# Softmax reciprocals repeated along 32 columns on VectorE and turned as two full tiles

## The chip, the cores and the metric

The kernel runs on one core of a Trainium2 chip. The metric is the device time of one execution in microseconds (us), and the time of a version is the median of several executions. TensorE is called PE below, VectorE DVE, ScalarE ACT, GpSimd POOL and SyncE SP.

## The reference

A layer of cross attention and a feed-forward layer with a sparse side path, for 8 batches of 512 tokens, 512 features and 16 heads of 32, all in fp32:

```python
x = x + xattn(layernorm(x), ctx, ctx, mask, bias, ...)
x = x + ffn(layernorm(x), ...)

# xattn
scores = einsum('bhqd,bhkd->bhqk', q, k) / sqrt(32)
scores = where(mask == 0, -1e9, scores) + bias
probs  = softmax(scores, axis=-1)
out    = einsum('bhqk,bhkd->bhqd', probs, v)
return out.reshape(B, S, D) @ Wo.T + bo
```

The softmax divides each row of exponentials by its sum. The change concerns only how that division reaches the output.

## The kernel before

The program has three parts: `project` (projections of queries, keys and values, mask tiles, splitting of the weights), `attend` (attention) and `blend` (output projection and feed-forward). Each is a block of its own with a program per engine, and the next begins when all engines have ended the one before. The change lies wholly in `attend`.

`attend` handles 32 groups, a group being one batch and four heads (`HG` = 4). They run in 8 rounds (`ROUNDS`) of 4 groups. A group has four **steps** of 128 queries, so a round has 16 steps, j = 0 to 15, and the stage has 128. One step has four tiles, one for each head, of 128 queries by 512 keys. Two steps, an even j and the odd one after it, make a **half** of 256 queries; there are 64 halves. The order on every engine is written out by hand, and semaphores with counts hold the engines together.

For each tile of a step:

- POOL subtracts bias from mask tile into `t_s` (line 706). It may run up to four steps ahead, since `t_s` has four buffers. In steps 1, 3, 5, 7, 9 and 11 of a round (`DVE_NBM`) DVE does the fourth tile's subtraction itself, on the scores in PSUM (`take_bias`, line 814).
- PE multiplies queries and keys into `ps_s` (line 739). The four products of a step start only when DVE has taken all four score tiles of the step before (`summed`).
- DVE adds scores and `t_s` and takes the row minimum in the same instruction (`row_min`, line 829).
- ACT takes the exponential and writes the sum of every row to `total` (line 880).
- One step later PE turns the exponentials with four transposes a tile (`turn`, line 750). ACT copies tiles 0 and 2 out of PSUM (line 867), DVE tiles 1 and 3 (`keep`, line 836). Tiles 0 and 2 share a PSUM bank, so the third tile is turned only when ACT has copied the first.
- PE multiplies with the values into `ps_o` (`weigh`, line 764), four heads side by side in strips of 32 partitions.

For each half:

- In the even step after the half, DVE takes the reciprocal of its 8 sums a partition (line 849: two steps by four heads). It stands behind that step's four `row_min` and two `keep`, and ahead of the `y` product of an older half (line 856) and of the next step's first `row_min`.
- In the odd step that follows, between the second and the third `turn`, PE brings these columns into rows (`spread`, line 768): for each of 2 steps and 4 heads a product of the head's one column, read 32 times, with the identity, into a strip of 32 partitions of `ps_s`. In the trace each of these 8 fp32 products is two weight loads and two matmuls, so 16 pairs. `spread` waits for the reciprocal and for the step's first `row_min`, whose scores lie in the same bank.
- ACT copies the result to `r_rows` (line 886), and DVE multiplies the finished half with it (`y`, line 856). SP stores `y`.

SP's queue loads queries, keys, values and mask tiles a round ahead. When every second round ends, POOL's own queue loads the next heads' bias tiles (line 693) between its subtractions.

Of the kernel before, what the change touches and what calls it, by code (L numbers as in the profile page):

```python
# [17 lines left out]
P = 128  # L18
# [10 lines left out]
DK = D // H  # L29
NT = S // P  # L30
NC = D // P
HG = P // DK
# [492 lines left out]
def attend(nc, ident, bias, q_d, k_d, v_d, pos_d, att_d, x, wo_d, bo, rawU, rawV, kept, ahead):  # L525
# [8 lines left out]
    NN = 4  # L534
# [4 lines left out]
    with ExitStack() as ctx:  # L539
# [10 lines left out]
        t_s = sb("t_s", [P, NN, HG, S])  # L550
        nmax = sb("nmax", [P, NN, HG])
        pT = sb("pT", [P, 2, HG, NT, HALF])
        total = sb("total", [P, 2, 2, HG])
        rinv = sb("rinv", [P, 2, 2, HG])
        r_rows = sb("r_rows", [P, 2, HALF])
        y = sb("y", [P, 2, S])

# [166 lines left out]
        @block.tensor  # L724
        def _(pe):
            pe.sem_inc(turned, NN * HG)

            def step(g, j, more):
                if more:
                    b, qt = j // GQ, j % GQ  # L730
                    if qt == 0:
                        pe.wait_ge(qk_in[b], 32 * g + 32)
                    if at := lagged(g, j, 1):
                        pe.wait_ge(summed, tiles(at) + HG)
                    if at := half_end(g, j, 3):
                        pe.wait_ge(rows_kept, half(at) + 1)
                    for i in range(HG):
                        rows = slice(i * DK, (i + 1) * DK)
                        pe.matmul(ps_s[:, i, :], q[rows, b, qt * P:(qt + 1) * P], k[rows, b, :],  # L739
                                  start=True, stop=True).then_inc(scored, 1)  # L740
                def turn(at, i):
                    if i == 0:
                        need(pe, kept_act, 2 * quad(at))
                    elif i == 2:
                        pe.wait_ge(kept_act, 2 * quad(at) + 1)
                    else:
                        need(pe, kept_dve, 2 * quad(at) - 2 + (i + 1) // 2)
                    pe.wait_ge(exped, tiles(at) + i + 1)
                    for kt in range(NT):
                        last = pe.transpose(ps_t[:, BANK[i], kt * P:(kt + 1) * P],  # L750
                                            t_s[:, at[1] % NN, i, kt * P:(kt + 1) * P], ident[:, :])
                    last.then_inc(turned, 1)

                def weigh(at, kt):
                    b, h = at[1] // GQ, at[1] % GQ // 2
                    if kt == 0:
                        if h == 0:
                            pe.wait_ge(v_in[b], 16 * at[0] + 16)
                        need(pe, y_done, half(at))
                        pe.wait_ge(kept_dve, 2 * quad(at) + 2)  # L760
                        pe.wait_ge(kept_act, 2 * quad(at) + 2)
                    for i in range(HG):
                        rows = slice(i * DK, (i + 1) * DK)
                        last = pe.matmul(ps_o[rows, :], v[:, b, kt, rows],  # L764
                                         pT[:, h, i, kt, :], start=kt == 0, stop=kt == NT - 1)
                    last.then_inc(weighed, 1)

                def spread(at):
                    pe.wait_ge(inverted, half(at) + 1)
                    pe.wait_ge(summed, tiles((g, j)) + 1 if more else TR * ROUNDS)  # L770
                    for n in range(2):
                        for i in range(HG):
                            last = pe.matmul(ps_s[i * DK:(i + 1) * DK, 0, n * P:(n + 1) * P],
                                             rinv[:, at[1] // 2 % 2, n, i:i + 1].broadcast_to([P, DK]),
                                             ident[:, :], start=True, stop=True)
                    last.then_inc(rows_turned, 1)

                at = lagged(g, j, 1)
                if at:
                    turn(at, 0)  # L780
                    turn(at, 1)
                if ended := half_end(g, j, 2):
                    spread(ended)
                if older := half_end(g, j, 3):
                    weigh(older, 2)
                if at:
                    turn(at, 2)
                    turn(at, 3)
                if ended:
                    weigh(ended, 0)  # L790
                    weigh(ended, 1)
                if older:
                    weigh(older, 3)

            walk(pe, step, 3)
# [12 lines left out]
        @block.vector  # L808
        def _(dve):
            def take_bias(g, j):  # L810
                b, qt, i = j // GQ, j % GQ, HG - 1
                if b == 0:
                    wait_bias(dve, g // (B // NG), qt)
                dve.tensor_tensor(out=ps_s[:, i:i + 1, :], in0=ps_s[:, i:i + 1, :], in1=bias_rows(i, i + 1, qt), op=ALU.subtract) \
                    .then_inc(nbm_dve, 1)
                dve.wait_ge(pos_in[b], 16 * g + 16)
                dve.wait_ge(turned, tiles((g, j)) + i + 1)
                dve.wait_ge(nbm_dve, count(nbm_by_dve, (g, j), i))

            def row_min(g, j, i):  # L820
                dve.wait_ge(scored, tiles((g, j)) + i + 1)
                if nbm_by_dve(j, i):
                    take_bias(g, j)
                    added = pos_rows(j // GQ, j % GQ, j % GQ + 1)
                else:
                    dve.wait_ge(nbm_pool, count(lambda j, i: not nbm_by_dve(j, i), (g, j), i))
                    added = t_s[:, j % NN, i:i + 1, :]
                gate(dve, passed)
                dve.tensor_tensor_reduce(t_s[:, j % NN, i:i + 1, :], ps_s[:, i:i + 1, :], added, 1.0, 3.0e38,  # L829
                                         ALU.add, ALU.min, nmax[:, j % NN, i:i + 1]).then_inc(summed, 1)  # L830

            def keep(at, i):
                dve.wait_ge(turned, HG * NN + tiles(at) + i + 1)
                half_free(dve, at)
                dst, src = keep_tile(at, i)
                dve.tensor_copy(dst, src).then_inc(kept_dve, 1)  # L836

            def step(g, j, more):
                if more:
                    for i in range(HG):  # L840
                        row_min(g, j, i)
                if at := lagged(g, j, 1):
                    keep(at, 1)
                    keep(at, 3)
                if at := half_end(g, j, 1):
                    p = at[1] // 2 % 2
                    dve.wait_ge(exped, tiles(at) + HG)
                    need(dve, rows_turned, half(at) - 1)
                    dve.reciprocal(rinv[:, p, :, :], total[:, p, :, :]).then_inc(inverted, 1)
                if at := half_end(g, j, 3):  # L850
                    p, h = at[1] // GQ % 2, at[1] % GQ // 2
                    dve.wait_ge(weighed, NT * (half(at) + 1))
                    dve.wait_ge(rows_kept, half(at) + 1)
                    if h == 0:
                        dve.wait_ge(y_out[p], 16 * (NG // 2 * at[0] + at[1] // GQ // 2) + 16)
                    dve.tensor_tensor(out=y[:, p, h * HALF:(h + 1) * HALF], in0=ps_o[:, :], in1=r_rows[:, at[1] // 2 % 2, :],
                                      op=ALU.mult).then_inc(y_done, 1)

            walk(dve, step, 3)

        @block.scalar
        def _(act):
# [6 lines left out]
            def step(g, j, more):  # L869
# [3 lines left out]
                for i in range(HG):  # L873
                    if i == 2 and at:
                        keep(at, 2)
                    if more:
                        act.wait_ge(summed, tiles((g, j)) + i + 1)
                        if j % 2 == 0 and i == 0:
                            need(act, inverted, half((g, j)) - 1)
                        act.activation(t_s[:, j % NN, i, :], t_s[:, j % NN, i, :], ACT.Exp, scale=-1.0,  # L880
                                       bias=nmax[:, j % NN, i:i + 1], accum_out=total[:, j // 2 % 2, j % 2, i:i + 1]) \
                            .then_inc(exped, 1)
                    if i == 0 and (ended := half_end(g, j, 2)):
                        act.wait_ge(rows_turned, half(ended) + 1)
                        need(act, y_done, half(ended) - 1)
                        act.activation(r_rows[:, ended[1] // 2 % 2, :], ps_s[:, 0, 0:HALF], ACT.Copy) \
                            .then_inc(rows_kept, 1)
# [708 lines left out]
```

## Time and profile before

| | us |
|---|---|
| median of 3 runs (1870.19 to 1871.78) | 1870.3 |
| the profiled execution's own time | 1870.34 |
| its span, first to last instruction | 1868.5 |
| `attend` within it, first score product to the start of `blend` | about 312 to 916.6 |
| busy over the span: PE | 1817.4 (97%) |
| DVE | 1044.4 (56%) |
| ACT | 797.2 (43%) |
| POOL | 876.1 (47%) |

The busy shares are means over three parts that are built differently; only the stretch from 312 to 916.6 us contains the lines of the change. A busy PE is not PE at its peak: matmuls are pipelined and their ends are modelled, so starts are the better measure there. In the chain of waits, "issue" is time in which an engine waited for nothing that the profile shows.

### The profile page before, as it was taken

What the parts mean: (1) busy time and instruction counts of PE and PEld (TensorE: products, weight loads), DVE (VectorE), ACT (ScalarE), POOL (GpSimd) and SP (SyncE); (2) the same over time, 40 slices, a digit from 0 to 9 for tenths busy, and PEclk for the clock granted to TensorE, in tenths of its full rate; (3) what the DMA queues carried; (4) which work ended last, traced back from release to release, by engine and by line L of the source; (5) the groups of instructions that cost most, each with busy time, mean ns of one, the idle gap of its engine ahead of it and who ended that gap; (6) DMA issues with size and microseconds to landing.
All of it is one profiled execution on the core that took longest, in us unless ns stands there. A gap on an engine that the chain in (4) does not pass through costs nothing.

```text
span 1868.5 us, 31638 instructions
## 1 busy us (share of the span) xinstructions
PE 1817.4 (97%) x11736; PEld 1357.8 (73%) x11736; DVE 1044.4 (56%) x2431; ACT 797.2 (43%) x1750; POOL 876.1 (47%) x702
## 2 busy tenths in 40 slices
PE   6999998999999999999899999999999999999999
PEld 5888886555555555555587888888888888888887
DVE  5555554998999899899764423334233342333311
ACT  3222222888888888888522312213122121221210
POOL 1211113999999999999432132231322313223121
PEclk9999998999999999999999999999999999999999
DMA  8888888635434433541334453554535545355453
GB/s 295 296 295 311 313 312 305 246 128 181 137 112 173 144 117 131 187 136 47 105 136 141 167 193 118 193 185 169 192 116 193 186 169 192 115 191 187 149 187 130
DMA packets 198153, 340.12 MB, mean 182 GB/s; under 512 B 10609, under 2 KB 52209, under 8 KB 197489
## 3 DMA queue, kind: packets, MB, share of 16 engines
q1 hardware_dynamic: 194736, 325.50, 50.5%
q0 software_dynamic: 3264, 12.58, 1.9%
q8 instruction: 96, 1.57, 0.3%
q14 instruction: 57, 0.46, 0.1%
HBM read 268.84 MB, written 69.21 MB: 181 GB/s over the span
## 4 chain that ended last, share of the span: by engine, by line
PE 49%; DVE 1%; ACT 0%; issue 0%; DVEq 0%
PE n_ps_h L1493 18%; PE n_ps_y L1514 18%; PE n_ps_m L1417 9%; PE n_ps_y L1417 3%; PE n_ps_m L1411 1%; DVE k_x L1263 0%; DVE h_bias L1182 0%; DVE k_x L1118 0%; PE n_ps_y L1411 0%; PE n_ps_h L1466 0%; PE n_ps_h L1469 0%; DVE h_k L1191 0%; DVE n_stats L1121 0%; DVE h_q L1205 0%; ACT L1373 0%
## 5 line engine op out<-in xcount | busy, mean ns | idle before, releaser
L1090 POOL TENSOR_TENSOR n_g_l<-h_pos,n_g_h 128x512 fp32r<-128x512 f32 x128 | 175.3, 1370 | 609.4 <-DVE n_g_h L1271 609.4
L880 ACT ACTIVATE a_t_s<-a_t_s,a_nmax 128x512 f32<-128x512 f32 x512 | 364.3, 715 | 16.1 <-DVE a_nmax L829 15.9
L1493 PE MATMUL n_ps_h<-n_zT_h,n_w 128*128 128x512 f32 x1024 | 337.9, 391 | 0.0
L829 DVE CUSTOM_DVE_ANT_0 a_t_s<-a_ps_s,a_t_s 128x512 f32<-128x512 f32 x464 | 295.3, 687 | 45.8 <-PE a_ps_s L739 28.6
L750 PEld LDWEIGHTS a_ps_t<-ident,a_t_s 128*128 128x128 f32 x2048 | 221.2, 142 | 136.7 <-issue 108.8
L706 POOL TENSOR_TENSOR a_t_s<-a_pos,a_bias_t 128x512 f32<-128x512 f32 x256 | 317.8, 1271 | 0.2
L1514 PE MATMUL n_ps_y<-n_w,n_g_h 128*128 128x512 f32 x1024 | 316.6, 390 | 0.0
L1373 ACT ACTIVATE h_pos<-n_ps_h 128x512 f32<-128x512 f32 x128 | 75.5, 597 | 522.0 <-PE n_ps_h L1493 521.9
L750 PE MATMUL a_ps_t<-ident,a_t_s 128*128 128x128 f32 x2048 | 281.5, 281 | 0.3 <-ACT a_pT L867 0.3
L1271 DVE CAST n_g_h<-h_pos 128x512 fp32r<-128x512 f32 x128 | 54.4, 427 | 388.4 <-ACT h_pos L1373 388.4
L1493 PEld LDWEIGHTS n_ps_h<-n_zT_h,n_w 128*128 128x128 f32 x1024 | 192.9, 188 | 39.9
L1514 PEld LDWEIGHTS n_ps_y<-n_w,n_g_h 128*128 128x128 f32 x1024 | 191.2, 188 | 38.9
L1493 PE MATMUL n_ps_h<-n_zT_l,n_w 128*128 128x512 f32 x512 | 199.7, 390 | 0.0
L1514 PE MATMUL n_ps_y<-n_w,n_g_l 128*128 128x512 f32 x512 | 199.3, 389 | 0.0
L867 ACT ACTIVATE a_pT<-a_ps_t 128x512 f32<-128x512 f32 x256 | 151.6, 592 | 75.5 <-PE a_ps_t L750 75.4
L836 DVE COPY a_pT<-a_ps_t 128x512 f32<-128x512 f32 x256 | 164.3, 683 | 1.8 <-PE a_ps_t L750 1.8
L739 PE MATMUL a_ps_s<-h_k,h_q 32*128 32x512 f32 x1024 | 146.9, 643 | 17.8 <-DVE a_nmax L829 10.8
L764 PE MATMUL a_ps_o<-a_pT,a_v 128*32 128x256 f32 x2048 | 149.9, 388 | 0.0
L343 POOL TENSOR_TENSOR p_wf_l<-p_wf,p_wf_h 128x2048 fp32r<-128x2048 f32 x8 | 37.0, 4628 | 185.9 <-ACT p_wf_h L463 185.9
L706 POOL TENSOR_TENSOR a_t_s<-a_pos,h_bias 128x512 f32<-128x512 f32 x96 | 119.6, 1270 | 0.0
L1493 PEld LDWEIGHTS n_ps_h<-n_zT_l,n_w 128*128 128x128 f32 x512 | 96.6, 189 | 19.8
L1514 PEld LDWEIGHTS n_ps_y<-n_w,n_g_l 128*128 128x128 f32 x512 | 96.1, 188 | 20.1
(181 smaller groups left out, 2662.9 us busy)
## 6 DMA issues: line engine op xcount, KB each, us to landing
n_w<-wf_d SPq DMA_DIRECT2D x256, 512.0 KB, 4.0
a_pos<-pos_d SPq DMA_DIRECT2D x24, 1024.0 KB, 6.3
a_bias_t<-in_bias POOLq DMA_DIRECT2D x9, 1024.0 KB, 6.8
p_x_raw<-in_x SPq DMA_DIRECT2D x8, 1024.0 KB, 10.2
p_m_raw<-in_mask SPq DMA_DIRECT2D x8, 1024.0 KB, 12.8
k_d<-p_k_s SPq DMA_DIRECT2D x8, 1024.0 KB, 12.2
pos_d<-p_pos SPq DMA_DIRECT2D x8, 1024.0 KB, 10.5
v_d<-p_v_s SPq DMA_DIRECT2D x32, 256.0 KB, 5.3
```

Of the source, the lines that this page charges most:

```text
L706: pool.tensor_tensor(out=t_s[:, j % NN, i:i + 1, :], in0=pos_rows(b, qt, qt + 1), in1=bias_rows(i, i + 1, qt), op=ALU.subtract).then_inc(n ...
L739: pe.matmul(ps_s[:, i, :], q[rows, b, qt * P:(qt + 1) * P], k[rows, b, :], start=True, stop=True).then_inc(scored, 1)
L750: last = pe.transpose(ps_t[:, BANK[i], kt * P:(kt + 1) * P], t_s[:, at[1] % NN, i, kt * P:(kt + 1) * P], ident[:, :])
L764: last = pe.matmul(ps_o[rows, :], v[:, b, kt, rows], pT[:, h, i, kt, :], start=kt == 0, stop=kt == NT - 1)
L829: dve.tensor_tensor_reduce(t_s[:, j % NN, i:i + 1, :], ps_s[:, i:i + 1, :], added, 1.0, 3.0e38, ALU.add, ALU.min, nmax[:, j % NN, i:i + 1] ...
L836: dve.tensor_copy(dst, src).then_inc(kept_dve, 1)
L867: act.activation(dst, src, ACT.Copy).then_inc(kept_act, 1)
L880: act.activation(t_s[:, j % NN, i, :], t_s[:, j % NN, i, :], ACT.Exp, scale=-1.0, bias=nmax[:, j % NN, i:i + 1], accum_out=total[:, j // 2 ...
L1090: pool.tensor_tensor(out=g_l[:, f % NG, :], in0=g_f[:, f % NG, :], in1=g_h[:, f % NG, :].bitcast(F32), op=ALU.subtract).then_inc(g_low, 1)
L1417: last = pe.matmul(dst, stationary, moving, start=start and n == 0, stop=stop and n == len(passes) - 1)
L1493: last = pe.matmul(ps_h[:, f % 2, :], stationary, moving, start=i == 0, stop=i == len(passes) - 1)
L1514: last = pe.matmul(ps_y[:, t, :], gs[i], w2[:, f % NW, j, :], start=f == 0 and m == 0, stop=f == NF - 1 and m == 2)
```

## The change

The reciprocal now reads each sum 32 times and writes 32 equal columns for each head, 256 elements a partition in place of 8. PE then turns each of the two steps' 128 columns as one full transpose of 128 by 128, in place of the four small products. `total` only gets a last axis of length 1. Nothing moves to another place in any engine's order; the mask tiles and their buffers are as they were.

```diff
-        total = sb("total", [P, 2, 2, HG])
-        rinv = sb("rinv", [P, 2, 2, HG])
+        total = sb("total", [P, 2, 2, HG, 1])
+        r_cols = sb("r_cols", [P, 2, 2, HG, DK])
...
                     for n in range(2):
-                        for i in range(HG):
-                            last = pe.matmul(ps_s[i * DK:(i + 1) * DK, 0, n * P:(n + 1) * P],
-                                             rinv[:, at[1] // 2 % 2, n, i:i + 1].broadcast_to([P, DK]),
-                                             ident[:, :], start=True, stop=True)
+                        last = pe.transpose(ps_s[:, 0, n * P:(n + 1) * P],
+                                            r_cols[:, at[1] // 2 % 2, n, :, :].rearrange("p h k -> p (h k)"), ident[:, :])
                     last.then_inc(rows_turned, 1)
...
-                    dve.reciprocal(rinv[:, p, :, :], total[:, p, :, :]).then_inc(inverted, 1)
+                    dve.reciprocal(r_cols[:, p, :, :, :], total[:, p, :, :, :].broadcast_to([P, 2, HG, DK])) \
+                        .then_inc(inverted, 1)
...
-                                       bias=nmax[:, j % NN, i:i + 1], accum_out=total[:, j // 2 % 2, j % 2, i:i + 1]) \
+                                       bias=nmax[:, j % NN, i:i + 1], accum_out=total[:, j // 2 % 2, j % 2, i, :]) \
```

## Rows read from the trace of the kernel before

**Rows 1.** Busy time of each engine in one stretch, 312 to 910 us (columns named first).

```profile
core 0: us, PE busy (x) PEld busy (x) DVE busy (x) ACT busy (x) POOL busy (x), PEclk, DMA share, GB/s
312.00:910.00 598.00, 580.23 (x6087) 333.48 (x6088) 537.14 (x1452) 516.57 (x1343) 588.92 (x480) 0.99 0.42 145
```

**Rows 2.** Waits, 310 to 920 us: total us, times, longest us.

```profile
PEld a_ps_s L739 <- DVE a_nmax L829: 50.3, 88, 5.7
...
DVE a_t_s L829 <- POOL a_t_s L706: 5.2, 11, 3.1
```

**Rows 3.** Timeline, step 5 of a round: start us, us, engine, line [idle before <-releaser].

```profile
635.72 1.14 PE L739 MATMUL a_ps_s<-h_k,h_q 32*128 32x512 f32 x8
...
636.42 0.19 DVE L849 RECIPROCAL a_rinv<-a_total 128x8 f32<-128x8 f32 x1
636.53 0.37 DVE L856 TENSOR_TENSOR a_y<-a_ps_o,a_r_rows 128x256 f32<-128x256 f32 x1
...
637.05 0.69 DVE L829 CUSTOM_DVE_ANT_0 a_t_s<-a_ps_s,a_t_s 128x512 f32<-128x512 f32 x1 [0.15 <-PE a_ps_s L739]
...
639.88 0.69 DVE L829 CUSTOM_DVE_ANT_0 a_t_s<-a_ps_s,a_pos 128x512 f32<-128x512 f32 x1 [0.29 <-DVE a_ps_s L814]
...
640.63 1.14 PE L739 MATMUL a_ps_s<-h_k,h_q 32*128 32x512 f32 x8
```

**Rows 4.** Timeline, DVE, step 1 of a round, where scores were ready early.

```profile
617.79 0.37 DVE L856 TENSOR_TENSOR a_y<-a_ps_o,a_r_rows 128x256 f32<-128x256 f32 x1
618.07 0.68 DVE L829 CUSTOM_DVE_ANT_0 a_t_s<-a_ps_s,a_t_s 128x512 f32<-128x512 f32 x1
```

**Rows 5.** Timeline, step 13 of a round up to the next step's first row minimum.

```profile
672.50 1.14 PE L739 MATMUL a_ps_s<-h_k,h_q 32*128 32x512 f32 x8
...
673.84 0.69 DVE L829 CUSTOM_DVE_ANT_0 a_t_s<-a_ps_s,a_t_s 128x512 f32<-128x512 f32 x1 [0.15 <-POOL a_t_s L706]
674.27 0.60 ACT L867 ACTIVATE a_pT<-a_ps_t 128x512 f32<-128x512 f32 x1 [0.36 <-PE a_ps_t L750]
...
674.65 0.40 PEld L773 LDWEIGHTS a_ps_s<-ident,a_rinv 128*32 128x32 f32 x16 [0.23 <-issue]
...
675.26 0.86 PEld L750 LDWEIGHTS a_ps_t<-ident,a_t_s 128*128 128x128 f32 x8 [0.20 <-issue]
...
678.62 0.69 DVE L829 CUSTOM_DVE_ANT_0 a_t_s<-a_ps_s,a_t_s 128x512 f32<-128x512 f32 x1 [1.05 <-PE a_ps_s L739]
```

**Rows 6.** Timeline, step 14, an even one without `spread`: first copy, third turn.

```profile
603.92 0.60 ACT L867 ACTIVATE a_pT<-a_ps_t 128x512 f32<-128x512 f32 x1 [0.62 <-PE a_ps_t L750]
...
604.82 0.86 PEld L750 LDWEIGHTS a_ps_t<-ident,a_t_s 128*128 128x128 f32 x8 [0.41 <-ACT a_pT L867]
```

**Rows 7.** Groups of DVE instructions: busy us, mean ns of one | idle before.

```profile
L849 DVE RECIPROCAL a_rinv<-a_total 128x8 f32<-128x8 f32 x64 | 12.3, 192 | 0.0
...
L1110 DVE TENSOR_TENSOR n_zT_l<-k_az,n_zT_h 128x512 fp32r<-128x512 f32 x4 | 2.5, 684 | 3.2 <-ACT n_zT_h L1343 3.2
...
L1247 DVE TENSOR_TENSOR h_q<-h_q,h_pos 128x256 f32<-128x256 f32 x4 | 1.4, 414 | 0.0
...
L1228 DVE TENSOR_SCALAR h_q<-h_pos,n_g_c 128x256 f32<-128x256 f32 x4 | 1.1, 346 | 0.0
...
L1217 DVE RECIPROCAL n_nrm_r<-n_nrm 128x4 f32<-128x4 f32 x1 | 0.2, 177 | 0.0
L1215 DVE TENSOR_SCALAR n_nrm<-n_nrm_s 128x4 f32<-128x4 f32 x1 | 0.2, 152 | 0.0
```

**Rows 8.** Timeline, the end of the stage and the first instruction of `blend`.

```profile
910.99 0.19 DVE L849 RECIPROCAL a_rinv<-a_total 128x8 f32<-128x8 f32 x1
...
911.24 0.38 PEld L773 LDWEIGHTS a_ps_s<-ident,a_rinv 128*32 128x32 f32 x16 [0.80 <-DVE a_rinv L849]
...
911.59 1.53 PEld L764 LDWEIGHTS a_ps_o<-a_pT,a_v 128*32 128x32 f32 x32
...
916.63 2.19 ACT L1343 ACTIVATE n_zT_h<-k_az 128x512 fp32r<-128x512 f32 x4 [4.29 <-PEq L539]
```

## The prediction
> **What bounds the kernel now.** I read the busy time by stretch first. In the attention stage POOL works 588.92 of 598 us and DVE 537.14 [rows 1]. A chain that long on POOL says that its subtractions set the pace, and that DVE has a tenth of its time to spare. The waits correct this picture: PE waits 50.3 us for DVE's row minima, while DVE waits for POOL only 11 times, 5.2 us in all [rows 2]. DVE therefore runs behind POOL nearly everywhere and catches up with it only at a few places. Between them PE and DVE form a loop of their own, and what lengthens that loop comes out at the end of the stage, as soon as the catching up fails. The last two rounds never catch up: no bias loads hold POOL there, and the stage ends with DVE, PE and the store of `y` [rows 8].
>
> The timeline shows the loop. In step 5 the score products start at 635.72; DVE takes the reciprocal, the `y` product and then, after 0.15 us of waiting for the scores, the first row minimum at 637.05. The fourth row minimum starts at 639.88 and lasts 0.69, until 640.57, and at 640.63 the next score products start [rows 3]. So from the first row minimum of such a step to the next step's products there is nothing but DVE: whatever makes that row minimum later makes the next step later by the same amount. Steps 1 to 11 (odd) of a round are of this kind, 6 in each of 8 rounds.
>
> How late may the reciprocal end without harm? The row minimum starts 0.52 us after the `y` product started (637.05 - 636.53) [rows 3]. Where scores were ready early it started 0.28 after it (618.07 - 617.79) [rows 4]. The difference, 0.24 us, is the slack ahead of the odd step.
>
> **What the change does on PE.** It takes away 16 pairs of weight load and matmul a half and adds two transposes. In step 13, where DVE waits for PE (1.05 us ahead of the next row minimum), `spread` begins at 674.65 and the third turn at 675.26, 0.61 us later [rows 5]. Eight transposes load in 0.86 us, 0.11 each [rows 5], so two take 0.21, and 0.40 us of PE time goes at each half, 64 x 0.40 = 26 us in all. Almost none of it reaches the path. The start stays: the first row minimum ends at 673.84 + 0.69 = 674.53, and `spread` follows 0.12 later, as it must, since the bank is shared. The end is covered too: the third turn needs ACT's first copy. In an even step, without any `spread`, it comes 0.90 us after that copy's start (604.82 - 603.92) and waits for ACT [rows 6]; in step 13 it comes 0.99 after (675.26 - 674.27) [rows 5]. I take 0.09 us for steps 13 and 15, two a round, 16 in all, and nothing for the others, where DVE ends the step. The bounds are 0 and 0.40.
>
> **What it does on DVE.** Each of 64 reciprocals goes from 8 to 256 elements. No row shows one of that size, so I bound it. From below: one of 8 elements takes 192 ns, and two 128x256 instructions take 346 and 414 [rows 7]; a product of two tensors goes from 414 to 684 ns between 256 and 512 elements, 1.05 ns an element, and at that rate the reciprocal would take 192 + 248 x 1.05 = 452. From above: reciprocals do not look like other instructions. One of 4 elements takes 177 ns, so four more cost 15 ns, 3.75 each; and just in front of it an instruction on the same four elements takes 152, so the reciprocal's four cost 25 ns more, 6.25 each [rows 7]. These are small differences of single rows, but both say several times 1.05. I take the middle of the two, 5.0 ns an element: 192 + 248 x 5.0 = 1432 ns, 1.24 us more than now. The range goes from 452 ns (346 at the least) to 192 + 248 x 6.25 = 1742.
>
> **The sum**, with 1.24 us more:
>
> - Odd steps 3 to 11 of the first round and 1 to 11 of the others, 47: 1.24 - 0.24 = 1.00 us each, +47.0. PE's gain is hidden there.
> - Steps 13 and 15, 16 in all: the first row minimum ends 1.00 later, so the third turn comes at 674.53 + 1.00 + 0.12 + 0.21 = 675.86 in the place of 675.26, +0.60 each, +9.6. Here the late reciprocal uses up what PE gained.
> - The last reciprocal stands bare: `spread` waits for it (0.80 us), and only then come the last products with the values (0.35 us after `spread` began) [rows 8]. Two transposes and the change of form behind them take about as long: +1.2.
> - What DVE waited for POOL, 5.2 us [rows 2], falls away, since DVE is now always behind: -5.2.
> - `project` and `blend` are untouched, and no queue or DMA is.
>
> Together +52.6 us on the profiled execution's 1870.34, which is at the median of the runs (1870.3): **1923 us**. With 3.75 ns an element (1122 ns, +0.93) the same sum gives 47 x 0.69 + 16 x 0.29 + 0.9 - 5.2 = +33, 1903 us; with 6.25 (+1.55) it gives 61.6 + 14.6 + 1.5 - 5.2 = +72, 1943. So the forecast's own range is 1900 to 1946.
>
> **Rivals.** *The reciprocal streams like a product, and nothing moves.* At 452 ns it ends 0.26 later, 0.02 past the slack. The last two rounds, 12 steps of the first kind and 4 of the second, give 12 x 0.02 - 4 x 0.09 = -0.1, the end +0.26, and earlier rounds are absorbed where DVE catches up with POOL: 1870.5 us. For it speaks that all other DVE rows of 256 elements lie between 346 and 484; against it the two small reciprocals. It decides at about 630 ns: 0.20 past the slack makes 12 x 0.20 = 2.4 in the last two rounds, 0.4 at the end, and about 1 that earlier rounds no longer absorb, 0.2% together. This is the case on the side of no change. The Trainium skill would support it: "Vector Engine (DVE) Microarchitecture Reference", section 5.2, gives built-in one- and two-source operations 1.0417 ns a column and about 75 ns fixed; no run here shows this for a reciprocal.
>
> *A reciprocal passes eight times over each element.* At eight times 1.05 ns it takes 192 + 248 x 8.4 = 2275 ns, +2.08: 47 x 1.84 + 16 x 1.44 + 2.1 - 5.2 = +106, 1977 us. Against it: at that rate four elements more would cost 34 ns, and the rows differ by 15. The Trainium skill would support it: "VectorE: DVE Perf Modes", the section on the fixed hardware budget, says that the reciprocal runs an iterative divide with a repeat count of 8. The trace agrees in direction, not in size.
>
> *PE's 0.40 us comes out whole, and the reciprocal hides.* If ACT's copy were no limit, 4 steps of the last two rounds would give 1.6 us, and at most all 16 give 6.4, 1864 us at the best. Rows 5 and 6 speak against it, and so does the loop on DVE.
>
> **Chances.** Forecast 0.57, streaming 0.29, eight passes 0.10, PE's gain whole 0.04. The runs of before lie within 0.1%, so 0.2%, 3.7 us, is about what can be told from no change. Faster by more needs the last rival: 0.03. Within 0.2% is the streaming case with a little of the others: 0.29. Slower: 0.68. The range reaches down to the streaming case and up to 6.25 ns an element, and leaves the eight passes out: 1869.5 to 1946 us.
>
> **What would show it.** Right: reciprocals of 1.1 to 1.75 us at line 847; the first row minimum of odd steps no longer waiting for PE's scores; POOL waiting for `turned`, which it hardly does now, so that its share of the stage falls; PE with 128 transposes where 1024 pairs were, and longer waits for `a_nmax`; `blend` unchanged. Wrong: a reciprocal under 630 ns, with POOL still busy 98% of the stage and the time at 1870; or reciprocals as long as forecast and the time unmoved, which would mean that the loop is not closed through the odd steps' first row minimum.

## The result, and the profile after

The changed kernel takes **1943.14 us** (median of 4 runs, 1942.02 to 1943.98) against 1870.24 for the kernel before (4 runs, 1870.11 to 1871.78): a ratio of **1.0387 [1.0369, 1.0405]**, 72.9 us more. The forecast was slower, 1923 us, with a range up to 1946: direction and mechanism hold, the size lies at the upper end. The profiled execution spans 1941.7 us.

The first thing to look up is the price that no row showed before. The group of the reciprocal (group of DVE instructions: busy us, mean ns of one | idle before):

```profile
L847 DVE RECIPROCAL a_r_cols<-a_total 128x256 f32<-128x256 f32 x64 | 111.5, 1743 | 0.0
```

It was 192 ns for 8 elements [rows 7], so the 248 added elements cost 1743 - 192 = 1551 ns, **6.25 ns each**. The working value was 5.0, the upper bound 6.25.

The stretch of the attention stage, read as [rows 1] was (us, busy time of each engine, granted clock, DMA share, GB/s):

```profile
core 0: us, PE busy (x) PEld busy (x) DVE busy (x) ACT busy (x) POOL busy (x), PEclk, DMA share, GB/s
312.00:980.00 668.00, 554.58 (x5190) 320.63 (x5190) 626.28 (x1451) 521.67 (x1340) 592.76 (x480) 0.99 0.39 130
```

POOL fell from 98% of the stretch (588.92 of 598) to 89% (592.76 of 668), and DVE rose from 90% (537.14) to 94%. The stretch is longer because the stage is: 604 us from the first score product to the start of `blend` before, 677 now. The waits of the stage name the same turn (total us, times, longest us):

```profile
PEld a_ps_s L772 <- DVE a_r_cols L847: 98.7, 64, 2.4
...
PE a_ps_s L772 <- DVE a_nmax L827: 83.4, 63, 1.3
...
POOL a_t_s L706 <- PE a_ps_t L750: 57.4, 74, 1.5
```

`spread` now waits for DVE at every one of 64 halves, and POOL waits 57.4 us for `turned` (PE's transposes free its buffers). DVE's own waits for POOL fell from 11 times and 5.2 us [rows 2] to 3 times and 3.5 us. In both kernels 3.1 us of that are one wait, for the first tile of the stage (timelines, before and after):

```profile
314.15 0.69 DVE L829 CUSTOM_DVE_ANT_0 a_t_s<-a_ps_s,a_t_s 128x512 f32<-128x512 f32 x1 [3.09 <-POOL a_t_s L706]
```

```profile
314.79 0.69 DVE L827 CUSTOM_DVE_ANT_0 a_t_s<-a_ps_s,a_t_s 128x512 f32<-128x512 f32 x1 [3.12 <-POOL a_t_s L706]
```

PE's own work became less: 128 pairs of load and product stand where 1024 stood, and PE's instructions over the whole program fell from 11736 to 10840, exactly those 896. In most steps it bought nothing, because PE waits there; experiment 1 shows what it bought in the others.

Step 15 of a round in the changed kernel shows the loop. It answers to [rows 3] up to the first row minimum, and to [rows 5] behind it (timeline: start us, us, engine, line, [idle before <-releaser]):

```profile
640.77 1.14 PE L739 MATMUL a_ps_s<-h_k,h_q 32*128 32x512 f32 x8
...
641.50 1.74 DVE L847 RECIPROCAL a_r_cols<-a_total 128x256 f32<-128x256 f32 x1
...
643.16 0.36 DVE L855 TENSOR_TENSOR a_y<-a_ps_o,a_r_rows 128x256 f32<-128x256 f32 x1
643.44 0.68 DVE L827 CUSTOM_DVE_ANT_0 a_t_s<-a_ps_s,a_t_s 128x512 f32<-128x512 f32 x1
...
644.24 0.20 PEld L772 LDWEIGHTS a_ps_s<-ident,a_r_cols 128*128 128x128 f32 x2 [1.54 <-DVE a_r_cols L847]
...
644.52 0.86 PEld L750 LDWEIGHTS a_ps_t<-ident,a_t_s 128*128 128x128 f32 x8
...
646.54 1.14 PE L739 MATMUL a_ps_s<-h_k,h_q 32*128 32x512 f32 x8
...
647.88 0.69 DVE L827 CUSTOM_DVE_ANT_0 a_t_s<-a_ps_s,a_t_s 128x512 f32<-128x512 f32 x1 [0.72 <-PE a_ps_s L739]
```

Reciprocal, `y` product and row minimum stand back to back, and the first row minimum starts 2.67 us behind the score products (643.44 - 640.77) and waits for nothing. Before, it started 1.33 us behind them (637.05 - 635.72) and waited 0.15 for the scores [rows 3]. The delay, 1.3 us, is that of the reciprocal less the slack. The row minimum of the next step still waits 0.72 us for PE, where it waited 1.05 in [rows 5]: at this place PE sets the end in both kernels.

From the first row minimum of one step to that of the next (worked out from starts in the two traces, in a round without stops for POOL):

| | before, us | after, us |
|---|---|---|
| even step to odd step | 4.26 to 4.29 | 5.59 |
| odd steps 1 to 11 to the next | 4.91 to 4.93 | 4.90 to 4.92 |
| steps 13, 15 to the next | 4.78 | 4.38 |
| pair with an odd step 1 to 11 | 9.17 to 9.21 | 10.49 to 10.51 |
| pair with step 13 or 15 | 9.04 to 9.07 | 9.97 |

The end of the stage answers to [rows 8]:

```profile
982.63 1.74 DVE L847 RECIPROCAL a_r_cols<-a_total 128x256 f32<-128x256 f32 x1
...
984.43 0.20 PEld L772 LDWEIGHTS a_ps_s<-ident,a_r_cols 128*128 128x128 f32 x2 [2.35 <-DVE a_r_cols L847]
...
984.79 1.45 PEld L764 LDWEIGHTS a_ps_o<-a_pT,a_v 128*32 128x32 f32 x32 [0.17 <-DVE a_y L855]
...
989.75 1.67 ACT L1342 ACTIVATE n_zT_h<-k_az 128x512 fp32r<-128x512 f32 x3 [4.46 <-PEq L539]
```

`spread` waits 2.35 us for the last reciprocal, where it waited 0.80. `blend` starts at 989.75 in place of 916.63, 73.1 us later, which is all of the difference: `blend` itself takes as long as it did. The stage accounts for 72.5 of it (676.5 us after 604.0, from the first score product on); 0.6 lies ahead of the stage.

### The profile page after: what moved, and what is told of

Same layout as the page of the kernel before. It is cut to its first block and busy times, and to the rows that moved or that the text cites. A ratio compares the mean times of both kernels' runs of the same rounds, so it can differ in the third digit from the quotient of the medians.

```text
span 1941.7 us, 29846 instructions
## 1 busy us (share of the span) xinstructions
PE 1793.3 (92%) x10840; PEld 1345.6 (69%) x10840; DVE 1135.5 (58%) x2431; ACT 803.1 (41%) x1750; POOL 880.0 (45%) x702
## 5 line engine op out<-in xcount | busy, mean ns | idle before, releaser
L706 POOL TENSOR_TENSOR a_t_s<-a_pos,a_bias_t 128x512 f32<-128x512 f32 x256 | 319.7, 1283 | 45.9 <-PE a_ps_t L750 44.0
L847 DVE RECIPROCAL a_r_cols<-a_total 128x256 f32<-128x256 f32 x64 | 111.5, 1743 | 0.0
```

What stands on the lines that cost most here:

```text
L706: pool.tensor_tensor(out=t_s[:, j % NN, i:i + 1, :], in0=pos_rows(b, qt, qt + 1), in1=bias_rows(i, i + 1, qt), op=ALU.subtract).then_inc(n ...
```

## The experiments

The theory: each reciprocal costs DVE 6.25 ns an element whatever else runs; what of it exceeds the slack of the odd steps goes round the loop of PE and DVE once a half; PE's shorter `spread` shows only in steps 13 and 15. Rivals: the wide tile or its repeated read makes the reciprocal long; PE's new transposes carry part of the loss; POOL does.

**1. The long reciprocal with the old products.** DVE writes the 256 elements, PE keeps its 16 small pairs and reads the first column of each head.

```diff
+                    dve.reciprocal(r_cols[:, p, :, :, :], total[:, p, :, :, :].broadcast_to([P, 2, HG, DK])) \
...
-                                             rinv[:, at[1] // 2 % 2, n, i:i + 1].broadcast_to([P, DK]),
+                                             r_cols[:, at[1] // 2 % 2, n, i, 0:1].broadcast_to([P, DK]),
```

> Half of the change: the reciprocal of 256 elements stays, PE goes back to the eight small products a half. Loop theory (the reciprocal's end delays the odd step's first row minimum): the reciprocal takes 1.74 us as in the changed kernel, 1.55 more than before, 1.32 past the slack of 0.24. 47 x 1.32 + 16 x 1.32 (steps 13 and 15 now also keep the 0.61 us of spread) + 1.5 at the end - 5.2 of waits for POOL = +80: 1950 us, 7 more than the changed kernel. Rival (the two whole-tile turns and their wait are what costs): near the kernel before, 1870 to 1875.

Measured: 1949.87 us (4 runs), 1.0419 [1.0403, 1.0435] of before; the reciprocal 1742 ns. DVE alone makes more than the whole loss, 79.4 us (the sum of the forecast with 1.55 us and without PE's gain: 63 x 1.31 + 1.5 - 5.2 = 78.8); the change's transposes give 6.5 us of it back (79.4 - 72.9, each against the kernel before of its own series). Nearly all of that lies in steps 13 and 15, which last 4.77 us to the next row minimum here and 4.38 in the changed kernel: 16 x 0.39 = 6.2. With DVE late, ACT's first copy is long done and PE's 0.40 us comes out whole.

**2. The transposes without the long reciprocal.** DVE's reciprocal stays at 8 elements; ACT widens it, ahead of its first copy in the odd step; PE turns two tiles as in the change.

```diff
...
+                if ended := half_end(g, j, 2):
+                    p = ended[1] // 2 % 2
+                    act.wait_ge(inverted, 2 * half(ended) + 1)
+                    need(act, rows_turned, half(ended) - 1)
+                    act.activation(r_cols[:, p, :, :, :], rinv[:, p, :, :, :].broadcast_to([P, 2, HG, DK]), ACT.Copy) \
+                        .then_inc(inverted, 1)
...
```

> The other half: DVE's reciprocal has 8 elements again, ACT writes the 32 columns a head in the gap ahead of its first copy of the odd step, PE turns two whole tiles. Loop theory with ACT's copy as the cover of PE's work: at most 0.09 us in steps 13 and 15, 0.4 us in the last two rounds, and nothing if ACT's extra 0.4 us delays its first copy: 1869.5 to 1871. Rival (PE's 0.40 us a half comes out): 1864 to 1868.

Measured: 1868.47 us (11 runs) against 1870.48 (21 runs), 0.9989 [0.998, 0.9998]. That is below what I expected and at the edge of what can be told from no change. The trace tells more than the time. Step 13 of the last round, timeline:

```profile
893.44 1.14 PE L740 MATMUL a_ps_s<-h_k,h_q 32*128 32x512 f32 x8
...
894.75 0.40 ACT L874 ACTIVATE a_r_cols<-a_rinv 128x256 f32<-128x256 f32 x1
...
895.21 0.60 ACT L866 ACTIVATE a_pT<-a_ps_t 128x512 f32<-128x512 f32 x1
...
895.60 0.20 PEld L773 LDWEIGHTS a_ps_s<-ident,a_r_cols 128*128 128x128 f32 x2 [0.22 <-issue]
...
895.86 0.86 PEld L751 LDWEIGHTS a_ps_t<-ident,a_t_s 128*128 128x128 f32 x8
```

The next score products start at 897.88, so the step takes 4.44 us in place of 4.78 (893.75 to 898.53 for the same step of the kernel before): 0.34 us gained, not 0.09. The third turn starts 0.05 us after ACT's copy ends (895.21 + 0.60). In the even step of [rows 6] it started 0.30 after the copy's end; there it follows `weigh` and PE idles 0.41 before it. Here it follows transposes of its own form. So my row was the wrong neighbour: ACT's copy does cover the third turn, but only to its own end. Whether the 0.30 us of [rows 6] come from the change of form or from the idle wait is not shown. Most of the gain is lost again where DVE catches up with POOL: the last step of round 3 and the first of round 4 (counted from 0) take 5.41 and 5.89 us where the kernel before took 4.78 and 5.53. Behind the last such place, three steps gain 1.0 us together, and the end of the stage, where ACT's widening stands bare, gives 0.4 of it back (12.9 us from the last step's first row minimum to `blend`, after 12.5). From the first score product to `blend` the trace shows 602.7 us in place of 604.0.

**3 and 4. A reciprocal of other lengths, old products.** `r_cols` gets 8 or 16 columns a head instead of 32, so 64 or 128 elements a partition. PE reads the first column, as in experiment 1.

```diff
...
+        RC = 8
+        r_cols = sb("r_cols", [P, 2, 2, HG, RC])
...
+                    dve.reciprocal(r_cols[:, p, :, :, :], total[:, p, :, :, :].broadcast_to([P, 2, HG, RC])) \
...
```

> A small dose: 8 columns a head, a reciprocal of 64 elements, PE with the small products. At 6.26 ns an element it takes 0.54 us, 0.35 more than before and 0.11 past the slack. Loop theory: 16 x 0.11 in the last two rounds and 0.35 at the end, +2.1; earlier rounds mostly absorbed where DVE catches up with POOL, 0 to 1: 1872 to 1874. Rival (each added nanosecond of DVE counts, no slack): 64 x 0.35 = 22, 1892. A reciprocal with a large fixed part (not 6.26 ns an element) would show another duration.

> A middle dose: 16 columns a head, 128 elements, PE with the small products. At 6.26 ns an element 0.94 us, 0.75 more, 0.51 past the slack. Loop theory: 63 x 0.51 + 0.75 - 5.2 = +28: 1898. Rival (each added nanosecond counts): 64 x 0.75 = 48, 1918. Rival (absorbed by POOL's pace up to the last two rounds): 16 x 0.51 + 0.75 = 9, 1879.

Measured: 1872.27 us (11 runs), 1.0008 [0.9999, 1.0017], with 8 columns; 1899.05 us (4 runs), 1.015 [1.0137, 1.0164], with 16. The reciprocals, groups of DVE instructions:

```profile
L850 DVE RECIPROCAL a_r_cols<-a_total 128x64 f32<-128x64 f32 x64 | 34.7, 543 | 0.0
```

```profile
L850 DVE RECIPROCAL a_r_cols<-a_total 128x128 f32<-128x128 f32 x64 | 60.3, 942 | 0.0
```

From 8 to 64 elements (543 - 192) / 56 = 6.27 ns each, to 128 (942 - 543) / 64 = 6.23, to 256 (1743 - 942) / 128 = 6.26: a straight line. The time is not one. At 543 ns, 0.35 us more than before, 64 reciprocals hold DVE 22 us longer and the kernel 1.8 us, within the bound of no change. At 942, 0.75 us more, it loses 28.6 us; the forecast's sum gives 63 x (0.75 - 0.24) + 0.8 - 5.2 = 27.7. The interval from an even step to the odd one shows the slack by itself: it is 4.26 to 4.29 us before, 4.39 with 8 columns and 4.79 with 16, so 0.10 to 0.13 us longer for 0.35 us of reciprocal and 0.50 to 0.53 for 0.75. The first 0.24 us are free. What passes at 8 columns passes in every such step, about 63 x 0.11 = 6.9 us, and is mostly given back at the starts of rounds 2, 4 and 6, which experiments 6 and 7 look at. The forecast put the point of decision at about 630 ns, between these two.

**5. DVE copies instead.** DVE takes 8 reciprocals and widens them with a copy within SBUF; PE turns two tiles.

```diff
...
+                    dve.reciprocal(rinv[:, p, :, :, :], total[:, p, :, :, :]).then_inc(inverted, 1)
+                    dve.wait_ge(inverted, 2 * half(at) + 1)
+                    dve.tensor_copy(r_cols[:, p, :, :, :], rinv[:, p, :, :, :].broadcast_to([P, 2, HG, DK])).then_inc(inverted, 1)
...
```

> DVE takes the small reciprocal (0.19 us) and then widens it with a copy of 256 elements that reads each value 32 times; PE turns two whole tiles. Is the price the reciprocal's own, or that of writing 256 elements from repeated reads? Loop theory with a copy priced as the 346 to 452 ns of other instructions of 256 elements: some 0.35 to 0.45 more on DVE, 0.1 to 0.2 past the slack, against it 0.34 of PE in steps 13 and 15 as the run with ACT's widening showed: 1870 to 1874. Rival (repeated reads are slow): the copy takes 1.6 us and the time is near 1943. Rival: the copy and POOL's subtractions block each other, the copy then takes up to 1.3 us longer and POOL's subtractions too: 1890 to 1930. The Trainium skill, SBUF - State Buffer, section Who interferes with whom, describes such an exclusive lock for copies within SBUF.

Measured: 1915.67 us (4 runs), 1.0239 [1.0222, 1.0256]: the loop's own estimate falls, and the time lies in the range of the third rival. The copy takes 293 ns at best, 951 on average and 3716 at worst. The longest one, and what POOL did at the time (timelines of DVE and of POOL):

```profile
472.91 3.72 DVE L850 COPY a_r_cols<-a_rinv 128x256 f32<-128x256 f32 x1
```

```profile
471.53 4.94 POOL L707 TENSOR_TENSOR a_t_s<-h_pos,a_bias_t 128x512 f32<-128x512 f32 x4
```

POOL's four subtractions end at 476.47, and the copy at 476.63, 0.16 us later. It is so everywhere: 62 of the 64 copies begin while POOL subtracts, and every one of them ends 0.15 or 0.16 us after a subtraction ended, be it the first, the second or the third since it began. The last two begin when POOL has none left, and take 293 ns:

```profile
957.81 0.29 DVE L850 COPY a_r_cols<-a_rinv 128x256 f32<-128x256 f32 x1
```

POOL's subtractions are as long as ever (1284 ns in the largest group against 1283 in the changed kernel). So the copy waits for POOL, and a subtraction that has begun does not wait for the copy: the third rival holds for the copy, by up to 3.4 us and not 1.3, and not for POOL. The Trainium skill, "SBUF — State Buffer", section "Who interferes with whom", says that a VectorE copy in a two-port mode and a GpSimd instruction exclude each other and that the one that issues second blocks fully; these rows agree as far as the copy is the second. They go beyond it where a copy, begun ahead of the next subtraction or the next two, waits for these too; which mode the copy ran in no row shows. The `y` products of the same trace show no such spread (409 to 423 ns). The mean copy and the handover around it, some 0.10 us (from the reciprocal to the row minimum behind `y`), give 47 x (1.05 - 0.24) + 16 x (1.05 - 0.24 - 0.40) + 1.0 - 5.2 = 40 us by the forecast's sum, where 45.5 were measured. The trace shows where more was lost: at five places the copy held DVE so long that PE stood idle for 2.5 to 3.6 us, and there the granted clock fell. Around one of them (stretches of the stage, columns as above):

```profile
442.00:450.00 8.00, 7.62 (x75) 4.12 (x75) 7.48 (x21) 7.03 (x20) 7.66 (x8) 1.00 0.33 93
450.80:453.20 2.40, 0.00 (x0) 0.00 (x0) 2.40 (x5) 0.12 (x1) 2.07 (x4) 1.00 0.17 67
455.00:458.00 3.00, 3.00 (x21) 0.73 (x12) 1.94 (x5) 1.92 (x6) 3.00 (x3) 0.50 0.96 303
459.00:468.00 9.00, 7.11 (x74) 4.25 (x75) 8.97 (x23) 7.06 (x18) 8.66 (x9) 1.00 1.02 373
```

```profile
456.22 2.09 PE L740 MATMUL a_ps_s<-h_k,h_q 32*128 32x512 f32 x8
```

PE did nothing for 2.4 us, the clock stood at 0.50 soon after (the lower of its two levels, 1.2 GHz), and the next step's score products took 2.09 us in place of 1.14. The five odd steps there last 5.91 to 6.02 us in place of 4.92 (two) and 4.38 (three), 6.9 us together, which covers what the sum left over.

**6 and 7. The change in two of eight rounds only.** In the other rounds the reciprocal writes one column and PE makes the old products.

```diff
...
+                    if at[0] in (0, 1):
+                        dve.reciprocal(r_cols[:, p, :, :, :], total[:, p, :, :, :].broadcast_to([P, 2, HG, DK])) \
+                            .then_inc(inverted, 1)
+                    else:
+                        dve.reciprocal(r_cols[:, p, :, :, 0:1], total[:, p, :, :, :]).then_inc(inverted, 1)
...
```

> The change in rounds 0 and 1 only; the other rounds as before. Loop theory: 12 odd steps with DVE's fourth subtraction by 1.32 and 4 of steps 13 and 15 by 0.90 are 19.4, less the 5.2 us that DVE afterwards no longer waits for POOL: 1884.5. Rival (each half costs the same wherever it lies): 72.9 / 4 = 18.2, 1888.5. Rival (POOL's pace absorbs what happens early): under 1876.

> The change in rounds 6 and 7 only. Loop theory: 11 x 1.32 + 4 x 0.90 + 1.5 at the bare end = 19.6, and nothing is absorbed: 1890. Rival (each half costs the same): 18.2, 1888.5. The difference to the run with the first two rounds is the absorbed 5 us by the loop theory, none by the rival.

Measured: 1885.59 us, 1.0082 [1.0067, 1.0097], in the first two rounds, and 1890.24, 1.0107 [1.0092, 1.0122], in the last two (4 runs each, against 1870.18). The last two cost 4.65 us more than the first two. Where the difference lies is seen in the length of each round, from its first score products to those of the next (worked out from starts in the traces, us):

| round | before | first two | last two |
|---|---|---|---|
| 0 | 76.61 | 84.42 | 76.63 |
| 1 | 73.36 | 83.00 | 73.26 |
| 2 | 75.38 | 74.58 | 75.38 |
| 3 | 73.26 | 73.26 | 73.26 |
| 4 | 75.13 | 73.61 | 75.14 |
| 5 | 73.25 | 73.27 | 73.26 |
| 6 | 74.39 | 73.26 | 82.78 |

In the kernel before, rounds 2, 4 and 6 are longer than 73.26 by 2.12, 1.87 and 1.13 us, 5.1 together: there DVE catches up with POOL, which has just loaded bias. With DVE made late in the first two rounds, round 2 is 0.80 us shorter although it holds one late step itself (its first, 1.33 us: the last reciprocal of round 1 ends there), so 2.1 us of waiting went; with 1.52 and 1.13 in rounds 4 and 6 that makes 4.8. With DVE late in the last two, only round 6 has something to give. So about 5 us are absorbed, as the forecast's last term says. But they are not the waits that it names. At these places the profile names no releaser: of DVE's idle time before row minima in the stage 7.2 us, 17 times, stand as "issue" before, and 1.9 us, 4 times, in the changed kernel, all four in round 0 (waits, before and after):

```profile
DVE a_t_s L829 <- issue: 7.2, 17, 0.5
```

```profile
DVE a_t_s L827 <- issue: 1.9, 4, 0.5
```

Each of the 17 row minima starts 0.17 us after a subtraction of POOL has ended, so it is POOL that they wait for. At the start of round 4 of the kernel before, POOL's fourth subtraction ends at 615.69 and the row minimum starts at 615.86:

```profile
610.70 4.99 POOL L706 TENSOR_TENSOR a_t_s<-h_pos,h_bias 128x512 f32<-128x512 f32 x4
```

```profile
615.86 0.69 DVE L829 CUSTOM_DVE_ANT_0 a_t_s<-a_ps_s,a_t_s 128x512 f32<-128x512 f32 x1 [0.54 <-issue]
```

**8. 256 stored elements read.** `total` gets 32 columns, of which ACT's sums fill the first and a memset the others, so that the reciprocal reads 256 different places. PE keeps the old products.

```diff
...
-                    dve.reciprocal(rinv[:, p, :, :], total[:, p, :, :]).then_inc(inverted, 1)
+                    dve.reciprocal(r_cols[:, p, :, :, :], total[:, p, :, :, :]) \
+                        .then_inc(inverted, 1)
...
```

> As the run with the long reciprocal and small products, but the reciprocal reads 256 stored elements (the sums lie in one column of 32, the rest is 1.0) in place of 8 elements 32 times each. If the price is the reciprocal's own: 1.74 us again, 1950. If it is the repeated read: about 0.45 us, 1870 to 1873.

Measured: 1951.73 us, one run, and 1742 ns a reciprocal, as in experiment 1 with 1742:

```profile
L849 DVE RECIPROCAL a_r_cols<-a_total 128x256 f32<-128x256 f32 x64 | 111.5, 1742 | 0.0
```

The repeated read is not what costs, and by experiment 5, whose copy writes 256 elements in 293 ns at best, nor is the wide tile. The operation is.

**9 and 10. A way to beat both.** POOL stops DVE mainly around the end of a pair of rounds. In number 10 DVE does the fourth subtraction of step 13 too, in rounds 0, 2, 4 and 6, where step 13 has room on DVE because PE ends it; nothing else changes. Number 9 is number 2 with the same edit.

```diff
...
-        def nbm_by_dve(j, i):
-            return i == HG - 1 and j in DVE_NBM
+        def nbm_by_dve(g, j, i):
+            return i == HG - 1 and (j in DVE_NBM or j == 13 and g % 2 == 0)
...
```

> The run in which ACT widens, and in every other round (0, 2, 4, 6) DVE also does the fourth subtraction of step 13, so that POOL has 1.25 us less in every two rounds, where POOL sets the pace up to the last two. Loop theory: -1.25 x 3 on POOL's pace in the first six rounds, +0.47 for step 13 of round 6 (its 4.44 becomes 4.91), on top of the 1868.5 of the run without it: 1865.2, 0.27% under the kernel before. Rival (DVE's loop already binds everywhere): +4 x 0.47, 1870.4.

> The kernel before with the same extra subtraction on DVE and no other change. Step 13 goes from 4.78 to 4.91. Loop theory: POOL's pace in the first six rounds -1.25 in every two, but DVE's waits for POOL there were only some 1.1 to 2.2 in every two rounds, so -3.0 to -3.7 in all, +0.13: 1867. Together with the run above it tells how much of a gain comes from PE's shorter step and how much from the moved subtraction.

Measured: number 9 takes 1866.05 us (8 runs), 0.9975 [0.9965, 0.9985]; number 10 takes 1866.09 (9 runs), 0.9978 [0.9968, 0.9988], against 1870.64 (16 runs). Both are faster than either kernel of this study, by a quarter of a per cent. In number 10's profiled run 3.7 us of that lie in the stage (600.3 us from the first score product to `blend`, after 604.0); the rest lies in `blend`, where the granted clock of the kernel before falls once to 0.50 (997 to 999 us) and that of number 10 doesn't. Between them there is no difference that these runs can show, so the subtraction carries the gain and ACT's widening adds nothing visible. POOL's and DVE's busy time in the stretch of [rows 1], number 10:

```profile
312.00:910.00 598.00, 583.38 (x6144) 335.03 (x6144) 540.49 (x1459) 516.67 (x1344) 584.44 (x476) 0.99 0.43 145
```

POOL made 476 instructions there in place of 480. Where the kernel before lost time at the start of round 4 (counted from 0; steps of 5.53 and 5.51 us from row minimum to row minimum, DVE waiting between tiles), number 10 runs the same steps in 4.26 and 4.91; its rounds 2, 4 and 6 take 74.34, 73.39 and 73.56 us. The subtraction of step 13 in all eight rounds was not tried.

## Why the prediction was right, and where it was off

**The mechanism held.** "From the first row minimum of such a step to the next step's products there is nothing but DVE": the even-to-odd interval grew by 1.30 to 1.33 us and the interval behind it did not move. Experiment 1 shows that DVE's reciprocal alone does it, and experiments 3 and 4 show, with 4.39 and 4.79 us for that interval, that it begins to count at the slack.

**The step that was mis-sized is the duration of the reciprocal.** The text took "the middle of the two, 5.0 ns an element", 1432 ns; it is 1743 ns, at its upper bound of 1742. Two small rows gave 3.75 and 6.25, and they were not equally good. The 3.75 came from the difference of two reciprocals of 4 and 8 elements at two places of the program, 15 ns; on the straight line of 6.25 these four would make 25, so 10 ns of difference between places took two fifths off the rate. The 6.25 compared a reciprocal with another instruction on the same elements just ahead of it, and hit, but by luck: the 177 ns of the four elements lie 10 ns above that straight line (192 - 4 x 6.25 = 167), and the other instruction's own elements were priced at nothing. A line through two points that lie 4 elements apart doesn't reach to 256.

**The sum with the measured price.** The rows gave +1.55 us at 6.25 ns, and the text's own sum for that end was 1943 us; the runs say 1943.14. With the pairs as the steps show them, 47 by 1.31 are 61.6 and 16 by 0.91 are 14.6; with the forecast's own terms for the end, 1.5, and for POOL, -5.2, that makes +72.5, against 72.9 in the medians and 72.5 in the stage of the two traces. The slack of 0.24 is confirmed by it (1.55 - 0.24 = 1.31; the pairs grew by 1.30 to 1.32). For steps 13 and 15 the same working gives 1.31 - 0.40 = 0.91 for 0.90 to 0.93.

**PE's gain was mis-sized where DVE is not late.** "I take 0.09 us for steps 13 and 15": in experiment 2 it is 0.34. In the changed kernel this number plays no part, since there the late row minimum and not ACT sets the third turn; that the text counted PE's 0.40 there in full, as an earlier end of `spread`, was right, and experiment 1, without it, loses 6.5 us more.

**The term for POOL, -5.2 us, is right in size by luck.** Of the 11 waits of [rows 2], the first, 3.09 us, is for the stage's first tile and stays (3.12 after); nine of the other ten, 0.15 to 0.21 us each, leave their steps as long as the others; only one, 0.47 us ahead of round 2, is of the kind that falls away. Nearly all of the 5.1 us that rounds 2, 4 and 6 lost stands under "issue", which [rows 2] doesn't show. One of these places is the start of round 6, so "The last two rounds never catch up" isn't so either. What the text says of the mechanism holds: DVE's row minima now run some 14 to 15 us behind POOL's subtractions in the middle of a round, at the four steps that POOL may run ahead, and POOL waits 57.4 us.

**The rivals.** *Streaming* is excluded by the group's row, 1743 ns and not 452; its point of decision, about 630 ns, agrees with experiments 3 and 4, where 543 ns cost 1.8 us and 942 cost 28.6. What was said for it was too much, too: one group of 256 elements in the trace of before, at line 1205, takes 470 to 1546 ns, 708 on average, and so doesn't lie between 346 and 484. With this falls, for this operation, what "Vector Engine (DVE) Microarchitecture Reference", section 5.2, of the Trainium skill gives for built-in operations, about 1.04 ns a column. *Eight passes* said 2275 ns; the measured 6.25 ns an element is three quarters of it. The Trainium skill's repeat count of 8 ("VectorE: DVE Perf Modes", on the fixed hardware budget) has the right direction and no number that these runs bear out. *PE's whole gain* is not reached: with the short reciprocal it is 0.34 of 0.40, and most of that is absorbed.

The clock is no part of it: the granted clock was 0.99 in the stretch before and after.

## What to carry to other kernels

Before a broadcast is moved into an operation that makes the data, ask for the price per element of that operation: at 6.25 ns an element a reciprocal should be taken on the few values that differ, and the repeating left to an engine that has time for it, here ACT with 0.40 us for the same 256 elements. PE time was saved here 64 times over and was worth 6.5 us, because PE waits for DVE in most steps; 1.55 us a half on the engine that the others wait for cost 79.4. And two rows of 4 and 8 elements don't price 256: here they gave 3.75 and 6.25 ns, and what decided was a run at another length. When waits go into a sum, see which of them lengthen a step: here most of the named ones didn't, and most of those that did carried no name.

## What the runs showed of the hardware that was not expected

- A reciprocal on VectorE takes 192, 543, 942 and 1743 ns for 8, 64, 128 and 256 fp32 elements a partition: 6.23 to 6.27 ns an element, and at 256 the same from stored as from repeated operands.
- A VectorE copy of 128x256 within SBUF took 293 ns with no GpSimd subtraction running and 491 to 3716 ns beside them, there always ending 0.15 or 0.16 us after one of them. The reciprocal, which reads and writes SBUF too, kept 1740 to 1746 ns beside the same subtractions.
- Two full transposes of 128x128 load in 0.20 us where 16 small pairs took 0.40, and the third turn can follow them directly (895.86 after 895.60); after the small products it came 0.61 after their start [rows 5].
